# Attention softmax with twelve exponentials a batch, each with its own bias and row sum

## What was changed

The tile `diff` and the pass that wrote it go, and so does the row sum `den` on VectorE. VectorE instead multiplies the 12 maxima of a batch by -1/8 (`shift`). ScalarE reads the scores from PSUM in twelve instructions a batch, one a head of 68 columns, each with its own column of `shift` as bias, and each also gives the row sum of its head. The counts of the chain's semaphore follow.

```diff
-        diff = sb("diff", [S, 2, 2, HP, S])
+        shift = sb("shift", [S, 2, 2, HP])
...
             def exponentials(k, b):
                 act.wait_ge(s_df, 2 * k + b + 1)
-                nc.scalar.activation(ex[:, b], diff[:, b], ACT.Exp, scale=float(DH) ** -0.5).then_inc(s_ex, 1)
+                for odd in range(2):
+                    for hp in range(HP):
+                        last = nc.scalar.activation(ex[:, b, odd, hp, :], bank[2 * b + odd][0:S, S * hp:S * hp + S], ACT.Exp,
+                                                    bias=shift[:, b, odd, hp:hp + 1], scale=float(DH) ** -0.5,
+                                                    accum_out=den[:, b, odd, hp:hp + 1])
+                last.then_inc(s_ex, 1)
...
                     mxs.then_inc(s_ach, 1)
-                    dve.wait_ge(s_ach, 6 * k + b + 1)
-                    for odd in range(2):
-                        sc = bank[2 * b + odd][0:S, 0:HEADS_COLS].rearrange("q (h k) -> q h k", k=S)
-                        sub = nc.vector.tensor_tensor(diff[:, b, odd], sc,
-                                                      mx[:, b, odd, :].unsqueeze(2).broadcast_to([S, HP, S]),
-                                                      ALU.subtract)
-                    sub.then_inc(s_df, 1)
+                    dve.wait_ge(s_ach, 4 * k + b + 1)
+                    nc.vector.tensor_scalar(shift[:, b], mx[:, b], -float(DH) ** -0.5, None, ALU.mult).then_inc(s_df, 1)
                 for b in range(2):
                     dve.wait_ge(s_ex, 2 * k + b + 1)
-                    nc.vector.tensor_reduce(den[:, b], ex[:, b], AX.X, ALU.add).then_inc(s_ach, 1)
-                    dve.wait_ge(s_ach, 6 * k + 2 * b + 3)
                     nc.vector.reciprocal(rden[:, b], den[:, b]).then_inc(s_ach, 1)
-                    dve.wait_ge(s_ach, 6 * k + 2 * b + 4)
+                    dve.wait_ge(s_ach, 4 * k + b + 3)
```

## The program it belongs to

```python
scores = jnp.einsum('bhnd,bhmd->bhnm', q, k) / SCALE      # SCALE = sqrt(64)
attn = jax.nn.softmax(scores, axis=-1)
h = jnp.einsum('bhnm,bhmd->bhnd', attn, v)
H = h.transpose(0, 2, 1, 3).reshape(x.shape[0], x.shape[1], HEADS * DIM_HEAD)
out = H @ w_o + b_o
```

## Baseline

| What | Value |
|---|---|
| median of 3 runs | 1114.39 us (1114.34 to 1115.13) |
| profiled execution, own time | 1115.64 us |
| its span in the trace | 1113.8 us |
| exponentials `ex`, first and last start | 102.5 and 336.1 us |
| first copy of `v` of one pair, and of the next | starts at 240.28 and 255.79 us |
| TensorE busy in the span | 82% |
| VectorE, ScalarE busy in the span | 64%, 58% |

### Its profile

How to read it: one execution, slowest core, us unless ns; L and a number is a source line. 1 busy time by engine, 2 the same in 40 slices (tenths; PEclk the granted TensorE clock), 3 DMA queues, 4 the chain that set the end, 5 groups by cost and what they waited for, 6 DMA issues and landing times.

```text
span 1113.8 us, 36536 instructions
## 1 busy us (share of the span) xinstructions
PE 913.8 (82%) x12707; PEld 853.8 (77%) x12708; DVE 710.3 (64%) x1779; ACT 650.5 (58%) x1420; POOL 471.7 (42%) x370
## 2 busy tenths in 40 slices
PE   5316999999995819969999999999999997877870
PEld 5215888888885708869998999999999997776770
DVE  1534655566554589966767666666757767766761
ACT  0295555555553312067777777777778767777760
POOL 2000000110000000057776777877777786645653
PEclk8657999999998555579999999999999999988985
DMA  9700000000003311045656455553645646766666
GB/s 235 211 0 1 6 8 8 6 5 8 8 8 97 126 80 61 2 129 115 159 113 148 75 115 110 107 122 67 162 66 119 149 68 186 176 181 181 176 154 210
DMA packets 65756, 110.19 MB, mean 99 GB/s; under 512 B 9794, under 2 KB 44260, under 8 KB 65092
## 3 DMA queue, kind: packets, MB, share of 16 engines
q1 hardware_dynamic: 34820, 72.30, 20.4%
q0 software_dynamic: 30912, 37.57, 20.0%
HBM read 83.29 MB, written 26.54 MB: 99 GB/s over the span
## 4 chain that ended last, share of the span: by engine, by line
PE 39%; DVE 4%; issue 4%; ACT 3%; DMA 3%; DVEq 2%; ACTq 1%; SPq 1%; POOL 0%; POOLq 0%
PE hps L1095 19%; PE ops L1104 18%; ACT w2h L1138 2%; PE xps L1079 2%; DMA w1lb<-b1s_d 1%; DVE hidl L1200 1%; DVE w2l L1188 1%; DVE part L1208 1%; DMA ysum<-yb_d 1%; ACT hid L1148 1%; DVEq L982 1%; DVEq L987 0%; DMA xg<-xrow_d,get_at 0%; ACTq L987 0%; DVEq L1208 0%
## 5 line engine op out<-in xcount | busy, mean ns | idle before, releaser
L1095 PE MATMUL hps<-xT,w1h 128*128 128x128 f16 x1836 | 257.5, 222 | 34.8 <-DMA w1lb<-b1s_d 21.7
L1104 PE MATMUL ops<-w2h,hidh 128*128 128x192 f16 x924 | 230.5, 249 | 13.9 <-DVE part L1208 13.9
L1031 POOL DMA_INDIRECT xg<-xrow_d,get_at x162 | 167.6, 1035 | 175.4 <-DVE get_at L1228 123.5
L1147 ACT ACTIVATE hidh<-hps 128x384 f16<-128x384 f32 x306 | 150.6, 492 | 138.6 <-PE ops L1104 115.5
L1104 PE MATMUL ops<-w2l,hidh 128*128 128x192 f16 x924 | 229.8, 249 | 0.0
L1104 PE MATMUL ops<-w2h,hidl 128*128 128x192 f16 x924 | 229.8, 249 | 0.0
L1200 DVE TENSOR_TENSOR hidl<-hid,hidh 128x384 f16<-128x384 f32 x306 | 170.2, 556 | 79.6 <-ACT hid L1148 58.8
L1095 PE MATMUL hps<-xT,w1lb 66*128 66x128 f16 x918 | 205.9, 224 | 0.0
L1095 PE MATMUL hps<-xT,w1hr 128*128 128x128 f16 x918 | 203.9, 222 | 0.0
L1095 PE MATMUL hps<-xT,w1l 128*128 128x128 f16 x918 | 203.4, 222 | 0.0
L1095 PEld LDWEIGHTS hps<-xT,w1h 128*128 128x128 f16 x1836 | 151.7, 100 | 44.3 <-issue 26.0
(11 more groups left out here) (205 smaller groups left out, 2003.0 us busy)
## 6 DMA issues: line engine op xcount, KB each, us to landing
raw<-in_W SPq DMA_DIRECT2D x33, 576.0 KB
raw<-in_W SPq DMA_DIRECT2D x33, 384.0 KB
raw1r<-in_W SPq DMA_DIRECT2D x66, 192.0 KB
xp<-in_xpT SPq DMA_DIRECT2D x9, 384.0 KB, 8.1
xg<-xrow_d,get_at POOLq DMA_INDIRECT x162
xrow_d<-xrow SPq DMA_DIRECT2D x1, 2176.0 KB, 6.6
attn_d<-ao SPq DMA_DIRECT2D x32, 51.0 KB
ya_d<-h SPq DMA_DIRECT2D x1, 1632.0 KB, 5.3
```

Source lines behind the costliest of these rows:

```text
L1031: pool.indirect_dma_start(xg[:, XROW * r:XROW * r + XROW], None, d["xrow"][:, :], bass.IndirectOffsetOnAxis(ap=get_at[:, r:r + 1], axis=0) ...
L1095: mm = nc.tensor.matmul(o, w, x, start=(k == 0), stop=(k == len(terms) - 1))
L1104: mm = nc.tensor.matmul(ops[:, 0:D], a[i][:, col], w[par][:, wcol], start=(i == 0 and c == 0 and a is hidh and w is w2h), stop=(i == 1 and ...
L1147: nc.scalar.activation(hidh[i][:, :], hps[i][:, 0:HALF], ACT.Gelu, scale=1.0 / WSCALE)
```

## Measured

New time over old: 1.0748, so slower.

| | before | after |
|---|---|---|
| median of 4 runs, us | 1114.37 (1112.1 to 1115.13) | 1196.86 (1193.2 to 1202.41) |
| ratio after to before | | 1.0748, interval 1.0704 to 1.0793 |
| profiled execution, own time, us | 1115.64 | 1196.87 |
| its span, us | 1113.8 | 1195.0 |
| first and last copy of `hT_h`, the heads' result | 110.3 and 346.3 | 115.5 and 428.2 |

The kernel is 82.5 us slower. In the two traces the last copy of `hT_h` comes 81.9 us later and the first weight load of the experts 82.3 us later, so the loss was complete when attention ended; from that weight load on the traces take 628.9 and 627.8 us.

A forecast was written before the change was run, and what follows sets the result against it. TensorE was taken to bound attention, held up by ScalarE's longer exponentials: 8.6 us more a pair, less 0.4, so 8.2, and 131 us over 16 pairs, giving 1245 us, range 1180 to 1305.

The forecast's parts named there:

- What bounds attention: Attention stage: TensorE is the bound, busy 15.64 of 16 us; VectorE's saving gives back only 0.42 us a pair.
- The pair grows by what its exponentials grow: ScalarE's queue between projection copies: TensorE waits behind the exponentials, so their growth lengthens each pair, 8.6 us less 0.4.
- The price of one exponential: ScalarE, each head: 0.28 us for the exponential with bias plus 0.10 to 0.20 for the row sum, 0.43 together.
- The clock: TensorE idles twice a pair for about 4 us, perhaps lowering the granted clock; nothing added, range widened upwards.

## Looking back

### Why the prediction was right on direction and mechanism and too high by half on the price

The prediction was 1245 us in a range of 1180 to 1305, a loss of 131 us; the time was 1196.86 us and the loss 82.5. The main cause is that ScalarE's exponentials of one batch went from 0.78 to 3.50 us, in a place of its queue where TensorE waits for what stands behind them; a pair of batches went from 15.51 to 20.37 us. The steps:

- **What bounds attention.** It was said that TensorE bounds it, busy 15.64 of 16 us, so that VectorE's saving is worth only the 0.42 us a pair in which TensorE waited for the second `prob`, the normalised probabilities. Right as long as nothing else grows: with the difference pass gone, the maximum not subtracted and no exponential split, the kernel took 1108.55 us against 1115.52 for the kernel before, measured beside it, and a pair was 0.43 us shorter. In the changed kernel VectorE's saving seems to have bought nothing of its own: the wait for `prob` is gone as well where the exponential is only cut in twelve and VectorE does all its old work.
- **The pair grows by what its exponentials grow.** Right, less about 0.2 us. TensorE needs the third copy of `v`, queued behind the first batch, and then the first copy of `qk`, behind both. Before, that copy of `qk` started at 243.88 us and was through at 244.39, and the first matmul that needed its bank started at 244.57 without a wait, a slack of 0.18:

```profile
244.57 0.28 PE L254 MATMUL fbank<-xq,wqkv_h 128*128 128x136 f16 x2
```

The sum 2 x (batch - 0.78) - 0.43 - 0.18 gives 1.4 us for a batch of 1.79, 2.6 for one of 2.40 and 4.8 for one of 3.50. A pair grew by 1.35 us with the exponential only cut in twelve (batch 1.79), by 2.70 with the bias column and PSUM as the source too (2.40), and by 4.86 with the row sum as well (3.50). The prediction left the slack out and took the shown duration of 0.87 us for the old exponential in place of its distance of 0.78. Each of the two is worth 0.18 us a pair, one up and one down: that they cancel is luck.

- **The price of one exponential.** This step failed in its size: 0.43 us a head was forecast and 0.29 measured. Over 24 heads that is 3.4 us a pair, about the whole gap between the 8.2 forecast and the 4.86 measured. An exponential with a bias column was put at 0.28 and takes 0.20: the price had come from a lone square root of four columns with a bias column, 0.329 us, raised to 0.38 for 68 columns, less 0.10 of overlap. The overlap was right, but the first exponential of a row lasts 0.30 us and not 0.38. The row sum was put at 0.10 to 0.20, with no row behind it, and takes 0.09, as an instruction of its own, `ACTIVATION_READ_ACCUMULATOR`, one a head. With 0.29 in the place of 0.43, the prediction's own sum would have given 2 x (3.50 - 0.87) - 0.4 = 4.9 us a pair and 78 in all.
- **The clock.** It was said that TensorE idles for about 4 us twice a pair, that the granted clock may fall, and that what is slowed is partly hidden in the next wait, so nothing was added. The two idle times are 2.9 and 0.9 us; the second is short because between the waits TensorE works for 3.4 us (251.25 to 254.65) on two projection steps, at half clock for most of it, where the same steps take 1.8 before the change. The granted clock does fall to 0.50 in each pair, and in twelve of fifteen intervals between one pair and the next the slow stretch is over before the second wait ends, and the pair takes 20.36 or 20.37 us. In the other three it lasts longer, and they grew by 5.25, 7.69 and 6.33 us in place of 4.86, 4.7 more together. Not all of that need be the clock: without the row sum on ScalarE the first two intervals also grew by 0.5 and 0.2 us more than the steady ones, the second of them at a granted clock of 0.99. Why the stretch is longer in these three pairs, no run shows. So 16 pairs x 4.86 = 77.8 us, and 4.7 for these, make 82.5 against the 81.9 by which attention's end moved. The term that was put at nothing is at most these 4.7 us.

What each part costs was measured by taking the change apart. Cutting each batch's exponential into twelve, with nothing else changed, took the kernel from 1115.52 to 1137.61 us: 0.149 us a head. Reading the scores from PSUM with a bias column instead of from a prepared difference took it to 1158.68: 0.200 a head. The accumulator read took it to 1196.86: 0.292 a head. In growth over the kernel before, measured beside each, that is 22.1, 43.2 and 82.5 us: 22 for the count, 21 for bias and source together, and 39 for the read, with the clock's part in it. In a steady pair of the kernel without the read the granted clock was 1.00, with the read 0.92; the steady pair grew by 2.16 us (18.21 to 20.37), which the 24 reads account for at 0.09 each, so 35 of the 39 us are the reads themselves and the rest is in the longer intervals.

Bias column and source were not separated by a run. The rows allow an estimate. Two exponentials of 408 columns from PSUM without a bias column fill 0.78 us, 0.39 each; less 340 columns at the 0.84 ns that lie between 0.149 us for 68 and 0.78 for 816, that leaves 0.10 us for 68 columns. By this estimate the bias column costs about 0.10 us a head, and reading from PSUM costs nothing over the 0.149 and may save 0.05.

The Trainium skill, page "ScalarE: Activation LUTs", section "What ACT_TABLE_LOAD costs", gives an ACTIVATE with immediate scale and bias 186 ns and 0.833 ns a column, with about 93 ns of overlap with its neighbour. For 68 columns that makes an estimated 150 ns, and the 149 measured without a bias column agree. The same section gives about 280 ns in place of 186 with a bias column, which makes an estimated 244. The 200 measured here, from PSUM, are less, and the measurement decides.

The list of waits could have misled. It puts 43.2 us on TensorE's wait for copies of `v`. With all copies of `v` moved ahead of the exponentials that wait was gone and the kernel took 1247.65 us, some 50 more: the wait came back at the copy of `qk`, in one piece of 6 to 8 us, and the work behind it began at half clock (granted clock 0.50, and the last two copies of `qk` 1.70 us apart in place of 0.89). For this kernel 1208 us had been expected, with no term for the clock.

### What to carry to other kernels

Before folding passes of one engine into options of another's instruction, count the instructions: a bias column for each head turns one instruction of 816 columns into 12, a row sum for each head makes them 24, and the price of a head, 0.15 to 0.29 us here against 0.065 in one wide instruction, outweighs the passes saved when those were off the path. Read what stands behind the grown work in that engine's queue, not the engine's idle share: ScalarE was idle for over 40% of attention before the change (busy 140.5 of 248 us), yet each microsecond more between two copies came out at the end, but for the 0.6 us a pair of an old wait and some slack. Price short instructions by the distance of their starts in a row of them, and take a wait's place in the list as a place, not as a price.

### What the runs showed of the hardware

- A row sum on ScalarE is a second instruction, `ACTIVATION_READ_ACCUMULATOR`. It starts 0.20 us after its exponential of 68 columns and holds the next one off by 0.09 us, though its shown duration is 0.20 to 0.29 us.
- In a long row of short ScalarE instructions the durations shown drift (0.30 to 0.39 us) while the distance of starts stays at 0.29.
- One idle stretch of TensorE of 6 us in each pair cost more than two of 2.9 and 0.9 us: with it the clock stood at 0.50 while the work that set the end of the pair ran. From the first copy of `qk` to the next pair's first copy of `v` it took 13.88 us in place of 11.42, and pairs took 23 to 25 us in place of 20.4.
- A fall of the granted clock is not by itself a loss: a steady pair of the changed kernel, at 0.92, was longer than one of the kernel without the accumulator read, at 1.00, by 2.16 us, which is 24 times the 0.09 us of a read.
